# First attention layer's scores from W a, the gate's end reordered, the last sums in two ranges

### What is the reference?

```python
def gat_layer(x, W, a_src, a_dst, bias, src, dst, heads, out_c, concat):
    n = x.shape[0]
    h = (x @ W).reshape(n, heads, out_c)
    al_s = jnp.einsum('nhc,hc->nh', h, a_src)
    al_d = jnp.einsum('nhc,hc->nh', h, a_dst)
    e = jax.nn.leaky_relu(al_s[src] + al_d[dst], NEG_SLOPE)
    m = jax.ops.segment_max(e, dst, num_segments=n)
    ex = jnp.exp(e - m[dst])
    z = jax.ops.segment_sum(ex, dst, num_segments=n)
    alpha = ex / (z[dst] + 1e-16)
    out = jax.ops.segment_sum(h[src] * alpha[:, :, None], dst, num_segments=n)
    ...
# end of the gate:
    alpha = jax.nn.sigmoid(jnp.einsum('bnf,gf->bng', h3, Wq[:, :F]) + jnp.einsum('bnf,gf->bng', qi, Wq[:, F:]) + bq)
    hn = alpha * jnp.tanh(qi) + (1.0 - alpha) * h3
# last layer: x @ W, scaled by 1/sqrt(degree) on both sides, summed over the edges, plus the bias and the residual
```

### What does the change do?

It has three parts.

- First attention layer: the host also passes W transposed (w1T, 128 x 4608, 2.36 MB) and the 16 attention vectors as a block matrix in bcol. TensorE multiplies them to W a (768 x 16) in 36 fp32 matmuls ahead of the transposes of the norm's output, where 13 dummy matmuls (`keep_warm`) stood. W a is split in a high part and a residue, and 12 matmuls give all scores (32 x 256) before the weight product. The score rows and columns are made from them by small matmuls between the weight blocks; the softmax steps of VectorE and ScalarE stand beside the product. VectorE's `tiles_heads` is gone, ten dummy matmuls ahead of the rows too, PSUM banks are assigned anew, and all eight heads have an exp buffer of their own (ES = 8).
- Gate end, in both gates: the two halves of the first alpha block stand ahead of each of the last two chunks' sums.
- Last layer: the third block of the product is made node tile by node tile in two banks; the high part and the residue are made in four pieces, the sums run in two column ranges (0 to 511, 512 to 767), high parts first; the bias is added ahead, and the output leaves in four stores instead of two.

```diff
-ES = 4
+ES = 8
 W_LN, W_AL1, W_PT = 18, 10, 20
+SEL_COL = 48 + NB
+ATT_COL = SEL_COL + 2 * H1
...
+        wa = alloc(gl, "wa", [P, KT, 4 * H1], F32R)
+        rowsS = alloc(gl, "rowsS", [P, N])
...
+        after = zs.enter_context(ExitStack())
+        tmp = alloc(after, "tmp", [P, 4, 256])
+        arow2 = alloc(after, "arow2", [P, 2, D])
+        after.close()
+        w1T = alloc(zs, "w1T", [P, KT, D])
...
-            return (0, 1, 3, 2)[p]
+            return (6, 7, 0, 1)[p]
...
+        def gcn_piece(n):
+            w = 512 if n < 2 else 256
+            cs = slice(0, 512) if n < 2 else slice(512, 768)
+            return n % 2, cs, ps[:, (3, 4, 0, 1)[n], 0:w], ps[:, (5, 6, 7, 2)[n], 0:w]
...
-            weights(done, G1A + 3 + RAW)
+            weights(done, G1A)
+            sp.wait_ge(S("red_done"), 2 * B * CPB)
+            sp.dma_start(w1T[:], ins["w1T"]).then_inc(S("w1T_in"), 16)
+            weights(G1A, G1A + 3 + RAW)
             sp.wait_ge(S("x_ready"), 2)
-            for dst, name, sem in ((arow1[:, :, 0:D], "att11", "arow1_in"), (b1row[:], "b1row", "b1row_in"),
-                                   (arow2[:], "att12", "arow2_in"), (brow[:], "brow1", "brow_in")):
+            for dst, name, sem in ((b1row[:], "b1row", "b1row_in"), (brow[:], "brow1", "brow_in")):
                 sp.dma_start(dst, ins[name].partition_broadcast(P)).then_inc(S(sem), 16)
+            sp.wait_ge(S("wa_mm"), 1)
+            sp.dma_start(arow2[:], ins["att12"].partition_broadcast(P)).then_inc(S("arow2_in"), 16)
             weights(G1A + 3 + RAW, NBLK)
-            for t in range(NT):
-                sp.wait_ge(S("lay_half"), 2 * 2 + t + 1)
-                sp.dma_start(out[t * P:(t + 1) * P, :], x[:, t, :]).then_inc(S("stored"), 16)
+            for n in range(4):
+                t, cs = gcn_piece(n)[:2]
+                sp.wait_ge(S("lay_half"), 2 * 2 + n + 1)
+                sp.dma_start(out[t * P:(t + 1) * P, cs], x[:, t, cs]).then_inc(S("stored"), 16)
+            sp.wait_ge(S("stored"), 16 * 4)
...
-                if k:
-                    keep_warm(W_LN if k > 1 else 13, 5 if k < 3 else 3)
+                if k > 1:
+                    keep_warm(W_LN, 5 if k < 3 else 3)
...
-                for r in range(2 * CPB - LAGR, 2 * CPB):
+                def alpha(half, j, o):
+                    i = WQ[g] + 3 * half + j
+                    if o == 0:
+                        w_wait(i)
+                    wb = wblock(i, KT, 256)
+                    for kt in range(KT):
+                        m = mm3(pe, ps[:, 2 * j + o, 0:N], tuple(q[:, kt, o * P:(o + 1) * P] for q in wb),
+                                tuple(h[:, kt, :] for h in ((h2H, h2L), (qiH, qiL))[half]), half == 0 and kt == 0,
+                                half == 1 and kt == KT - 1)
+                    if o:
+                        m.then_inc(S("w_used"), 1)
+                for o, r in enumerate(range(2 * CPB - LAGR, 2 * CPB)):
+                    alpha(0, 0, o)
                     reduce(base + 6 * CPB + r, g * B + 7, r, 1 if r % CPB in UNF else None)
                     if (r + 1) % CPB in UNF:
                         reduce(base + 6 * CPB + r + 1, g * B + 7, r + 1, 0)
                 gather(g * B * 3 + 23, 1)
-                for half, b_pair in enumerate(((h2H, h2L), (qiH, qiL))):
-                    if half == 1:
-                        pe.wait_ge(S("qi_lo"), g + 1)
-                    for j in range(3):
-                        i = WQ[g] + 3 * half + j
-                        w_wait(i)
-                        wb = wblock(i, KT, 256)
-                        for o in range(2):
-                            for kt in range(KT):
-                                m = mm3(pe, ps[:, 2 * j + o, 0:N], tuple(q[:, kt, o * P:(o + 1) * P] for q in wb),
-                                        tuple(h[:, kt, :] for h in b_pair), half == 0 and kt == 0,
-                                        half == 1 and kt == KT - 1)
-                        m.then_inc(S("w_used"), 1)
+                for j in (1, 2):
+                    for o in range(2):
+                        alpha(0, j, o)
+                pe.wait_ge(S("qi_lo"), g + 1)
+                for j in range(3):
+                    for o in range(2):
+                        alpha(1, j, o)
...
+                def scores(_):
+                    pe.wait_ge(S("wa_lo"), 1)
+                    for kt in range(KT):
+                        if kt % 2 == 0:
+                            pe.wait_ge(S("lnL"), 3 + kt // 2 + 1)
+                        pe.matmul(ps[0:4 * H1, 5, 0:N], wa[:, kt, :], hT[1][0][:, kt, :], start=kt == 0, stop=False,
+                                  skip_group_check=True)
+                        m = pe.matmul(ps[0:2 * H1, 5, 0:N], wa[:, kt, 0:2 * H1], hT[1][1][:, kt, :], start=False,
+                                      stop=kt == KT - 1, skip_group_check=True)
+                    m.then_inc(S("sc_mm"), 1)
+                def columns(_):
+                    pe.wait_ge(S("sc_row"), 1)
+                    for t in range(NT):
+                        m = pe.matmul(ps[:, 5, N + t * H1:N + (t + 1) * H1], rowsS[0:4 * H1, t * P:(t + 1) * P],
+                                      bcol[0:4 * H1, SEL_COL + H1:SEL_COL + 2 * H1], start=True, stop=True)
+                    m.then_inc(S("col_mm"), 1)
                 def rows(p):
-                    if p:
-                        pe.wait_ge(S("gh_hi"), p)
                     for k in range(2):
-                        m = score_rows(2 * p + k, row_bank(p), k)
+                        h = 2 * p + k
+                        m = pe.matmul(ps[:, row_bank(p), k * N:(k + 1) * N],
+                                      bcol[0:4 * H1, SEL_COL + h:SEL_COL + h + 1].broadcast_to([4 * H1, P]),
+                                      rowsS[0:4 * H1, :], start=True, stop=True)
                     m.then_inc(S("rows_mm"), 1)
+                def weights(j):
+                    if j < 2:
+                        wide(G1A + j, j, 3, hT[1])
+                    else:
+                        natural(G1A + 2, 2, hT[1])
...
-                    exp_transposes(h, h % ES, 4 + h % 2)
+                    if h == 1:
+                        pe.wait_ge(S("gh_hi"), 2)
+                    exp_transposes(h, h % ES, 5 - h % 2)
                 def outputs(h):
                     pe.wait_ge(S("pT_ready"), h + 1)
-                    if h == 4:
-                        pe.wait_ge(S("lr_ready"), 4)
+                    if h == 0:
+                        pe.wait_ge(S("gh_hi"), 3)
+                    if h % 4 == 0:
+                        pe.wait_ge(S("lr_ready"), h + 4)
...
-                keep_warm(W_AL1, 6)
-                pe.wait_ge(S("al_ready"), 1)
                 for step in order.split():
-                    {"r": rows, "t": trans, "o": outputs, "g": elu_transposes}[step[0]](int(step[1]))
+                    {"a": scores, "c": columns, "W": weights, "r": rows, "t": trans, "o": outputs,
+                     "g": elu_transposes}[step[0]](int(step[1]))
...
+            pe.wait_ge(S("w1T_in"), 16)
+            for kt in range(KT):
+                for ct in range(KT):
+                    m = pe.matmul(ps[:, 5, kt * 2 * H1:(kt + 1) * 2 * H1], w1T[:, ct, kt * P:(kt + 1) * P],
+                                  bcol[:, ATT_COL + ct * 2 * H1:ATT_COL + (ct + 1) * 2 * H1], start=ct == 0, stop=ct == KT - 1)
+            m.then_inc(S("wa_mm"), 1)
             transposes(1)
-            for j in range(2):
-                wide(G1A + j, j, 3, hT[1], ("lnL", 3))
-            natural(G1A + 2, 2, hT[1])
-            attention_N("r0 r1 r2 r3 t0 t1 o0 t2 o1 t3 o2 t4 o3 t5 o4 t6 o5 g0 t7 o6 o7")
+            attention_N("a0 W0 c0 r0 r1 W1 r2 r3 t0 W2 t1 t2 o0 t3 o1 t4 o2 t5 o3 t6 o4 o5 g0 t7 o6 o7")
...
-            natural(GCN + 2, 0, hT[1])
-            pe.wait_ge(S("gh_lo"), 3)
-            for dt in range(NT):
-                for fc in range(2):
-                    for st in range(NT):
-                        c = cntS[:, st, dt * P:(dt + 1) * P]
-                        for k, h in enumerate((hH, hL)):
-                            m = pe.matmul(ps[:, 4 + 2 * dt + fc, 0:384], c, h[:, st, fc * 384:fc * 384 + 384],
+            w_wait(GCN + 2)
+            wb = wblock(GCN + 2, KT, 256)
+            for t in range(NT):
+                for kt in range(KT):
+                    m = mm3(pe, gcn_piece(2 + t)[2], tuple(h[:, kt, t * P:(t + 1) * P] for h in hT[1]),
+                            tuple(q[:, kt, :] for q in wb), kt == 0, kt == KT - 1)
+                m.then_inc(S("gcn_mm"), 1)
+            for half in range(2):
+                cs = gcn_piece(2 * half)[1]
+                for k, h in enumerate((hH, hL)):
+                    for dt in range(NT):
+                        dst = gcn_piece(2 * half + dt)[3]
+                        for st in range(NT):
+                            if dt == 0:
```

(129 more changed lines are left out.)

4 lines of the change are left out of this document (removed).

### What does the profiler show before the change?

The page is one execution under the profiler, slowest core; times in us unless marked ns, Lnnn a source line. Parts: engine busy times, 40 slices in busy tenths (PEclk is TensorE's granted clock), DMA queues, the critical chain, the costliest instruction groups (busy, mean ns, idle before and its releaser), DMA issues.

```text
span 751.8 us, 12329 instructions
## 1 busy us (share of the span) xinstructions
PE 695.0 (92%) x4269; PEld 583.8 (78%) x4275; DVE 498.9 (66%) x870; ACT 441.5 (59%) x598; POOL 478.7 (64%) x381
## 2 busy tenths in 40 slices
PE   6999999989999999999989999999778989989986
PEld 3658889867777779889867777789567967878966
DVE  6983264489999952215489999952588566975363
ACT  3962444688888844544588888854452425546421
POOL 0003696698999967995689999979321427644720
PEclk9999999999999989999999999999987999989999
DMA  8031354262113213563261113044621253323101
GB/s 342 32 126 43 121 190 152 78 162 56 43 42 83 86 43 126 168 209 128 78 175 43 43 49 78 1 169 167 211 84 43 85 217 126 127 85 126 44 22 42
DMA packets 19455, 79.75 MB, mean 106 GB/s; under 512 B 3536, under 2 KB 3920, under 8 KB 19152
## 3 DMA queue, kind: packets, MB, share of 16 engines
q1 hardware_dynamic: 18832, 75.45, 31.4%
q10 hardware_dynamic: 576, 3.67, 1.2%
HBM read 65.74 MB, written 0.79 MB: 88 GB/s over the span
## 4 chain that ended last, share of the span: by engine, by line
PE 63%; DVE 19%; POOL 5%; issue 5%; ACT 5%; DMA 1%; SPq 1%; DVEq 0%; POOLq 0%; ACTq 0%
PE ps L301 12%; PE ps L303 12%; PE ps L302 12%; PE ps L577 8%; PE ps L594 6%; DVE prod L1415 6%; POOL fold L1197 3%; PE ps L472 2%; PE ps L558 2%; POOL wL L1181 2%; PE ps L404 2%; ACT ps L968 2%; PE ps L604 1%; PE ps L473 1%; ACT wH L851 1%
## 5 line engine op out<-in xcount | busy, mean ns | idle before, releaser
L1181 POOL TENSOR_TENSOR wL<-wraw,wH 128x512 fp32r<-128x512 f32 x201 | 259.3, 1322 | 228.4 <-ACT wH L851 199.0
L1415 DVE TENSOR_TENSOR prod<-ps,qT 128x1024 f32<-128x1024 f32 x192 | 223.2, 1219 | 10.7 <-PE ps L594 7.7
L1197 POOL TENSOR_TENSOR fold<-prod 128x512 f32<-128x512 f32 x176 | 219.3, 1283 | 15.9 <-PE ps L594 14.4
L968 ACT ACTIVATE ps<-ps 128x1024 f32<-128x1024 f32 x192 | 192.0, 1010 | 30.3 <-PE ps L577 26.3
L577 PE MATMUL ps<-sel,lhs 128*128 128x512 f32 x384 | 139.4, 446 | 17.1 <-DVE prod L1415 13.0
L851 ACT CAST wH<-wraw 128x1536 fp32r<-128x1536 f32 x70 | 103.5, 1479 | 66.4 <-PE ps L303 65.9
L594 PE MATMUL ps<-eye,fold 128*128 128x128 f32 x704 | 108.5, 278 | 2.5 <-POOL fold L1197 2.2
L594 PEld LDWEIGHTS ps<-eye,fold 128*128 128x128 f32 x704 | 88.6, 147 | 21.1 <-issue 2.3
L577 PEld LDWEIGHTS ps<-sel,lhs 128*128 128x128 f32 x384 | 58.7, 192 | 37.2 <-DVE prod L1415 29.7
L301 PE MATMUL ps<-wH,hTH 128*128 128x512 f32 (+1 forms) x216 | 80.5, 372 | 4.1 <-DVE hTL L1249 3.2
L303 PE MATMUL ps<-wH,hTL 128*128 128x512 f32 (+1 forms) x216 | 79.6, 368 | 0.0
(11 more groups left out here) (202 smaller groups left out, 1330.8 us busy)
## 6 DMA issues: line engine op xcount, KB each, us to landing
wraw<-in_weights SPq DMA_DIRECT2D x70, 768.0 KB, 4.4
lhs<-qgH SPq DMA_DIRECT2D x32, 96.0 KB, 2.8
lhs<-qgL SPq DMA_DIRECT2D x32, 96.0 KB, 2.4
lhs<-hgH SPq DMA_DIRECT2D x14, 192.0 KB, 2.7
lhs<-hgL SPq DMA_DIRECT2D x14, 192.0 KB, 3.1
arow<-in_att ACTq DMA_DIRECT2D x1, 2048.0 KB, 9.3
qT<-in_qT SPq DMA_DIRECT2D x1, 1536.0 KB, 8.5
arow<-in_att SPq DMA_DIRECT2D x2, 768.0 KB, 7.2
```

The costliest lines, as they stand in the source:

```text
L968: act.activation(z, z, ACT.Sigmoid).then_inc(S("sig_ready"), 1)
L1181: m = pool.tensor_tensor(wL[:, i % SPL, cs], wraw[:, i % RAW, cs], f(wH[:, i % SPL, cs]), ALU.subtract)
L1197: pool.tensor_tensor(fold[:, k % FR, :], src[:, 0:CH // 2], src[:, CH // 2:CH], ALU.add)\
L1415: dve.tensor_tensor(prod[:, k % PR, :].rearrange("p (l n) -> p l n", n=NB), banks(2 * (k % ZR), 2).rearrange("p (l n) -> p l n", n=NB), q. ...
```

### How long did it take before?

| | value |
|---|---|
| time, median of 3 runs | 753.59 us (748.5 to 754.13) |
| profiled execution, its own time | 753.63 us |
| its span in the trace | 751.8 us |
| TensorE matmul (PE) busy | 695.0 us, 92% |
| VectorE (DVE) busy | 498.9 us, 66% |
| ScalarE (ACT) busy | 441.5 us, 59% |
| GpSimd (POOL) busy | 478.7 us, 64% |
| granted TensorE clock, mean | 0.976 |

### Faster or slower?

New time over old: 0.9918, so faster.

| | before | after |
|---|---|---|
| median, 14 runs each | 753.80 us (748.5 to 755.66) | 746.37 us (744.16 to 750.35) |
| ratio | | 0.9918, 95% interval 0.9894 to 0.9942 |
| span of the profiled execution | 751.8 us | 743.4 us |
| VectorE busy | 498.9 us | 491.5 us |
| granted TensorE clock, mean | 0.976 | 0.979 |

The kernel is 7.4 us faster, a little under half of the 15.5 us that were forecast, and 746.4 us lies above the forecast range of 731 to 745. The two spans differ by 8.4 us; the next table says where. Its lengths are taken between instants that both traces name: the last matmul of a gate's main loop and its last sigmoid (A, B); the add behind the second gate and the softmax's first maximum (C); that maximum and the last start of a weighted sum of the eight heads (D); the first and the last start of the one-head layers' sums (E); and from there the end (F).

What follows compares the result with a forecast made beforehand. The prediction took three stretches to be bounded by dependences between engines, with VectorE the limit behind the first softmax maximum. Its terms of -9, -4 and -2.5 us took 753.6 us down by 15.5 to 738, 8 times in 10 between 731 and 745.

Steps and rivals of the forecast that it cites:

- the attention layer -9: First attention layer: scores made before the rows let the maxima and the VectorE work behind them come earlier, about -9 us.
- the two gate ends -4: Gate end, twice: two slices of the next product go in where TensorE waits for GpSimd's fold, 2 us each time.
- the last layer -2.5: End: the first range's sums run while the second's residue is made, and the last addition is smaller, -2.5 us.
- the product W a falls where TensorE otherwise waits for the norm, and costs nothing: First attention layer: W a fills TensorE's wait for the norm at no cost, if the transposed W has landed.
- The prediction's own way to a slower kernel: W a ahead of transposes: late W (some 10 us) or half clock in the weight product (13 us), about 762 us; slower 0.01.
- those of the first maximum: First attention layer: small product at 536.4 (1.7 us), weight block (4.1 us), rows and copy (2.8 us); maxima near 545.3.
- the forecast's 9: First attention layer: the softmax's maxima open near 545.3 instead of 554.12, some 9 us earlier.
- the VectorE work behind them shifts by as much: First attention layer: VectorE, the limit behind the maxima at 11.79 of 12 us busy, moves some 9 us earlier with them.

### Why the prediction missed

The forecast was 738 us, in a range of 731 to 745, by three terms: the attention layer -9, the two gate ends -4, the last layer -2.5. Measured: 746.4 us. Two of the three terms were wrong. In the traces the attention layer got 5.6 us longer, a miss of 14.6 us, of which 8.8 lie before the softmax's first maximum and 5.8 behind it. That the kernel became faster all the same is owed to the last layer and to a higher granted clock in untouched stretches, and in that the direction of the forecast was lucky.

**The main cause of the shortfall: the product W a is on the path.** The step that failed is "the product W a falls where TensorE otherwise waits for the norm, and costs nothing". It was set against a wait without a price of its own. Its 36 fp32 matmuls are 72 instructions, and they took 13.8 us where the wait for the norm leaves about 5.6; the transposes of the norm's output, which stand behind it, began 8.3 us late. Of the 13.8 us, 72 instructions at the full-clock price of 0.104 us make 7.5 us (worked out; no run had the whole product at full clock), and the other 6.3 us are the fall of the granted clock to 0.50, 1.4 us after the product had begun. So it would not have fitted at full clock either. With a sixth of the matmuls the kernel took 740.3 us, 6.1 us less. With that, 13 wide dummy matmuls behind it that held the clock at 1.00, and one exp of ScalarE moved ahead, it took 737.8 us, 8.5 us less. That this meets the forecast number is chance: in that kernel the attention layer is 4.7 us shorter than before, not 9, the gate ends gave little, and the clock in untouched stretches did the rest. The transposed W itself was in time: its transfer was issued at 495.6 and landed 9.1 us later, long before 521.5. The prediction's own way to a slower kernel had named both halves, a product ahead of the transposes and a fall of the clock behind it. It placed the fall in the weight product, where it did not come, and gave the whole a chance near nothing; its terms add up to 761 us, not 762, and those of the first maximum to 545.0, not 545.3, which changes nothing.

The Trainium skill, "TensorE: Matmul & The Clock Gate", section "LDWEIGHTS (loading the stationary operand)", says that a weight load takes as long as its columns divided by 1.2 GHz. For 128 columns that is an estimate of 107 ns, and by it the product would be 7.7 us; the trace agrees at full clock with 104 ns an instruction. At a granted clock of 0.50 the trace has 198 ns, and the measurement decides. The Trainium skill, "FP8 and Floating Point Precision", section "TensorE Precision Notes", counts four passes through the array for true fp32; the trace has two instructions for each matmul of the program, each at the length above, and shows nothing below an instruction.

**The softmax opened as early as forecast, and gave it back.** From the first matmul behind the norm to the first maximum it took 17.7 us before and 8.6 us after: 9.1 us, the forecast's 9. The next step failed: "the VectorE work behind them shifts by as much". From the first maximum to the last weighted sum the stage grew from 26.8 to 32.6 us. Before, VectorE was its limit, busy 11.79 of 12 us in one window. The maximum opened earlier because two of the three weight blocks were put behind it, and the forecast had no term for them: in the stage TensorE went from 18.8 to 26.4 busy us, VectorE only from 23.2 to 24.5. TensorE became the limit, and its 26.4 us and two waits for an exp of ScalarE, 6.2 us together, are the 32.6. The longer wait, 4.3 us, was for the exp of head 6, which stood behind an elu exp that itself waited 5.6 us. With that exp moved ahead TensorE's waits fell by 1.5 us and the stage took 28.7 us in the trace, the other 2.4 us by a higher granted clock (0.94 instead of 0.84). Ten timed runs gave 746.6 us, so this part of the account is seen in the traces and not confirmed by time.

**The gate ends were mis-sized.** The forecast took TensorE to wait for GpSimd's fold, and counted 2 us in each gate for two slices of the alpha product put between the last sums. TensorE's timeline of the kernel before shows sums and a gather where the forecast had a wait:

```profile
494.48 0.63 PE L594 MATMUL ps<-eye,fold 128*128 128x128 f32 x4 [0.53 <-POOL fold L1197]
494.95 0.53 PE L604 MATMUL ps<-bcol,accT 128*128 128x32 f32 x4
495.62 0.66 PE L594 MATMUL ps<-eye,fold 128*128 128x128 f32 x4
496.84 0.66 PE L594 MATMUL ps<-eye,fold 128*128 128x128 f32 x4 [0.56 <-POOL fold L1197]
...
498.83 0.63 PE L604 MATMUL ps<-bcol,accT 128*128 128x32 f32 x4 [0.46 <-ACT accT L961]
```

The marked waits add up to 1.55 us, below the 2 us counted, and in the changed kernel only one of the three was gone. In its place TensorE waited for GpSimd's split of a later weight block, which took 5.5 us there:

```profile
505.55 0.36 PE L315 MATMUL ps<-qiH,wH 128*128 128x256 f32 x1 [0.33 <-POOL wL L1249]
```

Between otherwise equal kernels the slices shorten each gate's end by 0.2 us. With the gate ends put back in their old order the kernel took 747.8 us, 1.5 us more, not separable from nothing.

**The last layer was right**: its end took 26.1 us instead of 29.1, -3.0 for a forecast of -2.5, and 26.1 to 26.4 us in each of the seven kernels that have this part. The first range's sums run while the last residue is made, as forecast.

**What made up for the lost attention term.** By these parts alone, the layer's +5.6 us, the gates' -0.4 and the end's -3.0, the kernel would have been slower. With the gate ends and the last layer changed and the attention layer left as before, the kernel took 747.1 us, 6.7 us under before, of which the end and the gates account for some 3.2 us in the traces. The rest is in stretches whose code is the same and whose granted clock differed: the first gate's end (35.8 us at a clock of 0.50 to 0.83, 32.5 to 32.7 us at 1.00) and the second block (119.5 us with 0.67 and 0.65 from 660 to 670 us, 115.4 us at 1.00). That the clock accounts for most of them is seen in the profiles: the mean granted clock over the two stretches was 0.90 and 0.97 before, and 1.00 in both in the changed kernel. The time of one kernel moves with it as well: runs of the kernel before took from 748.5 us at a mean clock of 0.985 to 758.6 us at 0.972. Why it fell there in the one and not in the other was not tried and stays open, as does the share of it that the change brought about.

### What carries over to other kernels?

Before putting a product "into a wait", price it by instruction: here an fp32 matmul of 16 moving columns was two instructions of 0.10 us, and of 0.20 us at the lower clock, and what has to fit is the wait in us, at either clock. When work is moved ahead of its old limit, add up once more what each engine has to do behind the new start (here two weight blocks of TensorE), and walk each engine's order from the new time: a step that was harmless behind a slower engine (here an exp behind an elu) becomes a stall. And read idle time from the brackets of the timeline, not from the distance between two rows of the chain.

### What was not expected of the hardware?

- The granted clock fell to 0.50 in a stretch in which TensorE is marked busy 12.70 of 12.70 us, with matmuls of 16 moving columns on 128-column weights. Pairs of 512-column matmuls between groups of twelve did not lift it (0.50 over 17 us). Thirteen 512-column matmuls behind twelve such passes kept it at 1.00, and an idle stretch in their place let it fall to 0.50.
- In the eight profiles, the four kernels with the whole W a product have the untouched second block at 115.4 to 116.3 us, the four without it at 117.8 to 119.5 us. One profile each is no proof, and no run was made for it.
- GpSimd's split of one weight block is three instructions of 1.3 us, 3.8 us as a rule. Behind each gate one split took 5.3 to 5.5 us, in the kernel before and in the changed one alike (499.9 to 505.4 us in the latter): one of its three instructions took 2.8 us, beside a VectorE instruction on 128x1536 elements (501.79 to 504.27 us). No run took the neighbour away.
